# A post-norm attention and expert layer: a later product with V, fewer first loads, earlier clears, gates by reciprocal, a bound from the gate's norm, one round of prefixes

### What does this kernel compute?

```python
# x: 16 batches x 256 tokens x 128 columns; 16 heads of 8 columns; latent of 32
q = x @ Wq + bq
latent = x @ Wl + bl
k = latent @ Wk + bk
v = latent @ Wv + bv
scores = einsum('bihd,bjhd->bhij', q, k) * 8 ** -0.5
out = einsum('bhij,bjhd->bihd', softmax(scores), v) @ Wo + bo
x = layernorm(x + out)

xt = x.reshape(4096, 128)
S = sigmoid(xt @ Wg).T              # 8 experts x 4096 tokens
G, I = top_k(S, 1024)               # each expert takes 1024 tokens
hid = gelu(einsum('ekh,ehf->ekf', xt[I], W1) + b1)
out = (einsum('ekf,efh->ekh', hid, W2) + b2) * G[..., None]
x = layernorm(x + zeros.at[I].add(out))
```

### What does the change do?

There are seven edits.

1. **Steps.** `PV_STEP` goes from (16, 18) to (17, 19), the `max` job from 4g + 5 to 4g + 6, the copy of the output (`O_STEP`) from 31 to 32. Every product with V now ends an odd step, and every job begins an even one.
2. **First loads.** Lanes 1 to 3 of the first pair are stacked for both sides at once (9 transfers of 512 columns in place of 18 of 256), after the load of the second pair's input and the four rows of -1. Lane 0 of side 0 is shared by ACT (one transfer) and SP (two). Four small loads (Wg, bv, bo, Wo) move from ACT's queue to SP's, where the second input load stood; the biases have two semaphores in place of one.
3. **Clears.** POOL no longer waits for the first pass; `centring` moves from DVE to POOL.
4. **Gates.** The power of -1 on POOL goes; DVE takes a reciprocal (`gate_rows`) 62 steps after the batch began, for the last two batches inside search rounds 1 and 4. POOL waits for the previous batch's gate before it overwrites `inverse`.
5. **Bound.** The search bound is made during attention from the norm of the gate's columns (jobs `bound` at step 60, POOL's `take_bound`, DVE at steps 90 to 98), in place of the five small steps after the last batch. The interval is wider, and `SEARCH_STEPS` goes from 12 to 13.
6. **Prefixes.** Both masks, above the interval and in it, are summed in one chain of PE products, and DVE makes the slots from them in three steps.
7. **b1 and the first cut.** The transpose of b1 becomes a job at step 220; the first half of the first expert's W1 is cut on POOL, behind the last batch's rows.

```diff
-SEARCH_STEPS = 12
+SEARCH_STEPS = 13
-ONCE_STEP = {"woT": 3, "wowg": 7, "bo": 11}
+ONCE_STEP = {"woT": 3, "wowg": 7, "bo": 11, "bound": 60, "b1": 220}
-PV_STEP, O_STEP, POWER_STEP = (LAG + 4, LAG + 6), 31, 56
+PV_STEP, O_STEP, POWER_STEP, GATE_STEP = (LAG + 5, LAG + 7), 32, 56, 62
+LATE_GATES = {1: BATCHES - 2, 4: BATCHES - 1}
-        at.setdefault(4 * g + 5, []).append(("max", g))
+        at.setdefault(4 * g + 6, []).append(("max", g))
...
+        def first_lane(queue, side, c, terms=(0, 2, 1)):
+            cols, lane = slice(0 if c else side * SEQ, (side + 1) * SEQ), slice(32 * c, 32 * c + 32)
+            for term in terms:
+                queue.wait_ge(first_k_cut if term == 1 else first_k_hi, side + 1)
+                queue.dma_start(k_pad[k_rows(term, c), 0, c, :, cols].bitcast(F32),
+                                (k_lo if term == 1 else k_hi)[lane, cols].bitcast(F32)
+                                ).then_inc(first_k_in[c][side], 16)
...
-            pool.wait_ge(first_full, 1)
             for c in range(LANES):
                 zero_keys(1, c)
...
                 pool.wait_ge(powered, b + 1)
+                if b:
+                    pool.wait_ge(gates_made, b)
                 g.tensor_scalar(inverse[:], neg_lg[:], 1.0, None, ALU.add).then_inc(plus_made, 1)
-                pool.wait_ge(plus_made, b + 1)
-                g.tensor_tensor(these, inverse[:].rearrange("p (t e) -> p t e", t=2),
-                                minus_one[:].rearrange("p (t e) -> p t e", t=2), ALU.pow).then_inc(gates_made, 1)
...
+            def take_bound():
+                copied_out(pool, ("bound", 0))
+                g.tensor_tensor(inverse_norm[:], norm_col[:], minus_half[:, 0:1], ALU.pow).then_inc(norm_inverted, 1)
+                pool.wait_ge(norm_inverted, 1)
+                g.tensor_tensor(bound_col[:], norm_col[:], inverse_norm[:], ALU.mult).then_inc(bound_made, 1)
...
+            pool.wait_ge(w1_hi_made, 1)
+            passed(pool, pool_waits)
+            g.tensor_tensor(w1_lo[:, 0], w1_buf[:, 0], w1_hi[:, 0].bitcast(F32), ALU.subtract).then_inc(w1_cut, 1)
...
+            def gate_rows(b):
+                dve.wait_ge(plus_made, b + 1)
+                v.reciprocal(rows[:, 2 * b:2 * b + 2, D:GATED], inverse[:].rearrange("p (t e) -> p t e", t=2)
+                             ).then_inc(gates_made, 1)
...
-            cut_w1(0, 0)
...
             for n in range(SEARCH_STEPS):
...
+                if n in LATE_GATES:
+                    gate_rows(LATE_GATES[n])
...
+            for which in range(2):
+                v.scalar_tensor_tensor(out=off_slot[:, which], in0=ps_a[:, which * NPART:(which + 1) * NPART],
+                                       scalar=-float(TOKENS), in1=masks[:, which].rearrange("p t e -> p (t e)"),
+                                       op0=ALU.add, op1=ALU.mult).then_inc(linked_step, 1)
+                dve.wait_ge(linked_step, linked.next())
+            v.scalar_tensor_tensor(out=slot[:], in0=off_slot[:, 0], scalar=float(TOKENS), in1=off_slot[:, 1],
+                                   op0=ALU.add, op1=ALU.add).then_inc(linked_step, 1)
```

200 lines of the change are left out of this document (87 added, 113 removed).

### Where does the old version spend its time?

The page is one execution under the profiler, slowest core; times in us unless marked ns, Lnnn a source line. Parts: engine busy times, 40 slices in busy tenths (PEclk is TensorE's granted clock), DMA queues, the critical chain, the costliest instruction groups (busy, mean ns, idle before and its releaser), DMA issues. The chain is left out here.

```text
span 594.1 us, 9958 instructions
## 1 busy us (share of the span) xinstructions
PE 425.1 (72%) x3381; PEld 320.0 (54%) x3381; DVE 325.0 (55%) x855; ACT 269.3 (45%) x551; POOL 334.0 (56%) x392
## 2 busy tenths in 40 slices
PE   5797999999999999999941128799827548393000
PEld 3664666766666666766520015699726548382000
DVE  4674777776767677777428888345413224131025
ACT  2263767777776767766720007433303123031007
POOL 3751444546474554544491035778878788787730
PEclk9797999999999999999975555699959688797555
DMA  3222223332333333231211000234424243233353
GB/s 81 69 55 52 52 59 87 97 82 51 75 68 84 78 73 74 50 76 42 86 43 36 0 1 25 56 83 76 78 49 68 51 76 61 46 40 28 31 159 142
DMA packets 44606, 37.71 MB, mean 63 GB/s; under 512 B 6288, under 2 KB 38640, under 8 KB 44560
## 3 DMA queue, kind: packets, MB, share of 16 engines
q1 hardware_dynamic: 32192, 28.15, 18.2%
q0 software_dynamic: 11264, 8.66, 10.9%
q10 hardware_dynamic: 1104, 0.32, 0.2%
HBM read 13.57 MB, written 10.62 MB: 41 GB/s over the span
## 5 line engine op out<-in xcount | busy, mean ns | idle before, releaser
L1193 DVE TENSOR_REDUCE row_max<-banks 128x2 f32<-128x512 f32 x256 | 172.2, 686 | 77.7 <-PE banks L954 77.0
L767 ACT ACTIVATE probs<-banks 128x512 f32<-128x512 f32 x256 | 147.8, 597 | 60.9 <-PE banks L974 58.8
L954 PE MATMUL banks<-k_pad,q_stack 96*128 96x256 f32 x512 | 128.2, 333 | 4.3 <-issue 4.1
L655 POOL DMA_INDIRECT summed<-v_flat,to_index x64 | 101.1, 1580 | 23.8 <-issue 20.8
L974 PE MATMUL banks<-q_stack,k_pad 100*128 100x256 f32 (+3 forms) x512 | 103.9, 286 | 0.2 <-DMA q_stack<-shift_t 0.2
L954 PEld LDWEIGHTS banks<-k_pad,q_stack 96*128 96x128 f32 x512 | 80.7, 195 | 37.2 <-DVE row_max L1193 20.2
L812 ACT ACTIVATE hT_flat<-banks,b_cols 128x512 f32<-128x512 f32 x64 | 42.8, 688 | 109.1 <-PE banks L1106 108.1
L991 PE MATMUL banks<-probs,v_flat 128*32 128x256 f32 x1024 | 82.5, 395 | 6.9 <-ACT probs L767 6.9
L974 PEld LDWEIGHTS banks<-q_stack,k_pad 100*128 100x128 f32 (+3 forms) x512 | 79.6, 191 | 2.6 <-ACT probs L767 1.2
L641 POOL DMA_INDIRECT v_flat<-x_table,from_index x64 | 64.6, 1009 | 24.5 <-issue 23.3
L1121 PE MATMUL banks<-w_buf,hT_flat 128*128 128x128 f32 x512 | 65.6, 284 | 0.9 <-ACT hT_flat L812 0.9
(11 more groups left out here) (220 smaller groups left out, 626.0 us busy)
## 6 DMA issues: line engine op xcount, KB each, us to landing
q_stack<-q_hi SPq DMA_DIRECT2D x32, 128.0 KB, 3.2
w_buf<-in_L_ffn_W SPq DMA_DIRECT2D x16, 256.0 KB, 3.3
k_pad<-k_hi SPq DMA_DIRECT2D x56, 64.0 KB
x_table<-rows SPq DMA_DIRECT2D x16, 136.0 KB, 2.8
rows<-in_L_attn_x SPq DMA_DIRECT2D x8, 256.0 KB, 2.8
q_stack<-q_lo SPq DMA_DIRECT2D x16, 128.0 KB, 3.4
summed<-rows SPq DMA_DIRECT2D x16, 128.0 KB, 2.7
hT_flat<-summed SPq DMA_DIRECT2D x4, 512.0 KB, 5.2
```

The lines of the kernel that those rows point to most:

```text
L655: g.indirect_dma_start(summed, bass.IndirectOffsetOnAxis(ap=to_index[:, side, c:c + 1], axis=0), y_out[:, side, c], None, compute_op=ALU.a ...
L767: s.activation(probs[:, h % 8], ps_second[:, h % 2], ACT.Exp, scale=SCALE).then_inc(exp_done, 1)
L954: mm = t_.matmul(ps_first[:, h % 3, i * SEQ:(i + 1) * SEQ], q_stack[0:ROWS_1, n % 2, side, t, i * P:(i + 1) * P], k_pad[0:ROWS_1, n % 2, c ...
L1193: v.tensor_reduce(row_max[:, c, 2 * t:2 * t + 2], ps_first[:, h % 3].rearrange("p (i j) -> p i j", i=2), AX, ALU.max).then_inc(first_free, 1)
```

### What were the times without the change?

| | before |
|---|---|
| median of 3 runs | 595.58 us (595.44 to 595.79) |
| profiled execution, its own time | 596.18 us |
| its span, first to last instruction | 594.1 us |
| mean granted TensorE clock | 0.842 |
| busy: PE / PEld | 425.1 us (72%) / 320.0 us (54%) |
| busy: DVE | 325.0 us (55%) |
| busy: ACT | 269.3 us (45%) |
| busy: POOL | 334.0 us (56%) |

### What was expected?

PE was taken to limit the attention and DVE the routing. The terms summed to -20.7 us, from the profiled 596.18 to 575.5; with the runs' median 0.6 lower, the forecast was 575.0 us, range 570 to 583.

### Faster or slower?

Run time went down by 3.6%.

| | before | changed |
|---|---|---|
| median | 595.54 us (4 runs, 595.44 to 595.79) | 574.01 us (4 runs, 573.39 to 575.32) |
| ratio, 95% interval | | 0.9641 (0.9623 to 0.9658) |
| profiled execution / its span | 596.18 / 594.1 us | 575.32 / 573.6 us |
| busy PE, DVE, ACT, POOL | 425.1, 325.0, 269.3, 334.0 us | 421.4, 318.6, 263.8, 289.1 us |

The forecast was 575.0 us with a range of 570 to 583. The changed kernel's own runs spread over 1.9 us; its profiled execution is its slowest run. The four runs of before beside them spread over 0.35 us, but the three sets of nine runs of before beside the experiments spread over 1.6 to 1.8 us (595.47 to 597.44 in all), so the changed kernel is not shown to scatter more than the old one. A second set of five runs of the changed kernel, beside the last experiments, gave 573.58 us (573.03 to 574.52), ratio 0.9627 (0.9614 to 0.9640).

A forecast was written before the change was run, and what follows sets the result against it.

The forecast's parts named there:

- The hole at pair 1: Attention, first passes of pair 1: earlier k loads remove PE's idle time and low clock there, -7.4 us.
- The product with V: Attention: moved behind a later second pass, the product no longer waits for an exponential, 28 waits, -6.9 us.
- The start: Before the attention's steady run: small loads moved from ACT to SP let lane 1 begin earlier, -2.0 us.
- Tail and bound: Last statistics to first search count: no POOL power in the way, bound made earlier, -5.2 us.
- The thirteenth round: Routing search: the additional round costs +2.0 us.
- The gates: Search rounds 1 and 4: two reciprocals on DVE cost +0.2 us, at most +0.4.
- Prefixes: Routing, search end to slots: reduction, copy and second round leave the chain, PE gets longer, -1.4 us.
- The cut on POOL: Early search rounds: cutting W1 on POOL costs 0, at most +1.3 us if it meets DVE's two-input operation.
- (a): Attention: the exponential stays the limit and the wait moves to a second pass; 582 us, chance 0.15.
- (b): Pair 1 and start: part of the hole stays or the start gains nothing; 578 to 584 us, chance 0.12.
- (c): Attention and start: more gain than counted, from jobs behind products or the start; 569 to 572 us, chance 0.1.
- (d): Attention: late rows of maxima stall PE at every group, slower than before; 613 us, chance 0.03.

The follow-up runs named there:

- old steps: Changed kernel with the product with V, the output copy and the row of maxima back at their earlier steps; 581.82 us, ratio 0.9756.
- old bound: Changed kernel with the largest logit found behind the last batch again and 12 search rounds instead of 13; 574.73 us, ratio 0.9633.
- late clears: Changed kernel with POOL again waiting for the first full set of inputs before clearing the keys of side 1; 573.49 us, ratio 0.9609.
- lane 1 first: Changed kernel with lane 1's k loads issued right behind the second input, ahead of the rows of minus one; 572.99 us, ratio 0.9598.
- old prefixes: Changed kernel with the prefixes in two rounds as before: rank of the ties, then selection and slots; 575.44 us, ratio 0.9649.
- gates on POOL: Changed kernel with the gates made by POOL's power again and the two reciprocals in the search left out; 575.48 us, ratio 0.9659.
- side 0 alone: Changed kernel with lane 1's side 0 loaded by itself ahead of the second input, its side 1 behind the third row of maxima; 572.73 us, ratio 0.9592.
- old loads: Changed kernel with the earlier order of the first k loads, the moved small loads staying on SP; 579.02 us, ratio 0.9711.
- transposes, x16: Changed kernel with the second input's four transposes made four times over, as unneeded work for PE; 571.46 us, ratio 0.9586.
- both, x12: Changed kernel with lane 1's loads ahead of the rows of minus one and the four transposes made three times over; 570.91 us, ratio 0.9578.
- both and five in front, x12: Changed kernel with lane 1's loads moved, the four transposes made three times, and five identity transposes before the centring product; 570.86 us, ratio 0.9583.

### Why was the prediction right, point by point?

**The hole at pair 1** (-7.4). Right: the two windows gave 5.88 + 1.84 = 7.7 us, 0.28 of it an exponential's wait that belongs to the next point. The loads did it, and the clears had no part in it. My chain of times was off in its parts. POOL had split k at 36.3 us, 1.0 earlier than I had it, while SP began to stack it at 38.98, 1.7 later; pair 1 began without a wait all the same. The clears have a part elsewhere, the 0.8 us behind g2 shown above.

**The product with V** (-6.9). Right in mechanism: 6.8 to 6.9 us in 28 waits come and go with the steps, and no wait of a second pass takes their place. The old steps cost 7.2 us in the trace and 7.8 us in the medians, so the term is a little larger than the row of waits says. (The order is as the change says, but for three jobs done once, at steps 3, 7 and 11, ahead of the first product with V: they stay odd.) Whether the rest is the place of the jobs behind a product was not tried by itself.

**The start** (-2.0). This is the term that failed. The issues went as counted: first k issue on SP 10.19, the last of lane 1 at 16.55 where I had 16.1. What failed is "the last lands 2.55 after its start". In the seven profiles in which a pass waited for this load in this place, that pass began 3.1 to 4.2 us after the issue: 16.21 to 19.32 in the second profile, 16.55 to 20.45 in the first, 16.25 to 20.42 with the old bound. The 2.55 came from a load of 32 KB at a DMA share of 0.11 (41 to 44 us in before); this one has 64 KB, as the page lists it, behind a load of 256 KB and six others. With the load moved forward it was 5.2 us, so a count of the loads ahead would not have given the time either. And what hangs on it is more than the wait itself: in all of these profiles the products from g1 to g2 are slow, 6.20 and 6.03 us in the two of the changed kernel where 3.91 is the time at 2.4 GHz, a loss of 2.1 to 2.3 us. In the kernel before the same stretch took 5.12 us at a granted 0.67, behind 0.80 us of idle time at 24.27 (PE waited for DVE's maxima), so a part of that loss was there already, hidden in a number that I did not look at. At equal steps g2 came 0.3 us later than before in the first profile and 1.6 us earlier in the second. The first of these is the wrong side of my bound of 0, by little; the time is in the range because the other terms held.

**Tail and bound** (-5.2). Right: 5.16 from the statistics to the first count. The rows of the two kernels divide it: POOL takes up the statistics 0.08 us after their end in place of 1.03 (at 307.23 in before), 0.95 us, where I had 1.05; the copy of the logits begins 0.73 us after PE's transposes do in place of 1.90, 1.17 us, since the first cut and b1 no longer stand ahead of it; and from that copy to the count it is 0.46 in place of 3.52, 3.06 us, the bound. The old bound put back cost 3.08, the same; the power put back cost 1.6, as it caught POOL at another point. **The thirteenth round** (+2.0) cost 2.03. **The gates** (+0.2) cost 0: the reciprocal of 16 columns takes 0.25 us and fits into the time in which DVE waits for PE's answer.

**Prefixes** (-1.4): 1.51 against before, 1.86 against the old form in the new kernel. **The cut on POOL** (0): it ended 0.56 us before the operation that it could have stopped. **The maxima's row**: it never held PE; the new steps lost nothing there.

**The rivals.** (a), a wait at the second pass, did not happen: L993 has no idle time in the page. (b), part of the hole or no gain at the start: its second half, no gain at the start, came in the first profile, without the 578 to 584 us that I gave it. (c), more than counted, did not come; the two versions with the wait filled and at most one load moved, 571.46 and 570.91 us, would lie in its range. (d), late rows of maxima, has no row in the trace.

**What the sum hides.** It came to -20.7, and the profiled executions differ by 20.86. So close a match is in part luck. Up to g2, at equal steps, the first profile is 0.3 us slower than before, where the start had -2.0: 2.3 us are missing. From g2 to the last y it gained 15.9 us where the two terms give 14.3. Of these, 7.4 are the hole, 7.2 the steps and 0.8 the window behind g2; 0.5 have no run of their own. From the last y to the slots it is 4.65 where the terms give 4.4, behind the slots 0.2, and around the span 0.36, for which I had nothing.

### What carries over to other kernels?

A short wait of PE at the start of a kernel, here at about 18 us, can cost more than its own length: look at the durations of the same products behind it, and compare them with a run where the wait is not there. A few matmuls that nobody needs, placed into the wait, are a cheap test for this, and here also a gain of 2.1 us. When a forecast hangs on a load's landing, do not take one row for it: give it a range. Here one and the same load took 3.1 to 4.2 us from issue to use, and 5.2 when it was issued earlier.

### What did the hardware show that I had not expected?

**The clock.** The table has every profile: PE's idle time ahead of lane 1's first pass, the time of the four transposes of the second input (ahead of that wait, 0.60 us at 2.4 GHz and 1.05 at 1.2), that of the first product of q behind it, and the way from g1 to g2.

| profile | idle us | four transposes | q | g1 to g2 |
|---|---|---|---|---|
| changed, first | 1.95 | 1.05 | 2.00 | 6.20 |
| changed, second | 1.63 | 0.60 | 2.03 | 6.03 |
| late clears | 2.06 | 0.76 | 2.00 | 5.91 |
| lane 1 first | 1.33 | 0.60 | 2.00 | 6.03 |
| old bound | 2.87 | 0.60 | 2.00 | 5.05 |
| old prefixes | 1.28 | 1.05 | 2.02 | 4.92 |
| gates on POOL | 1.47 | 1.05 | 2.00 | 4.87 |
| old steps (g2 a step earlier) | 1.37 | 1.05 | 1.91 | 4.77 |
| side 0 alone | 0.71, ahead of the transposes | 1.09 | 2.03 | 6.25 |
| old loads | none | 0.90 | 1.10 | 3.95 |
| transposes, x16 | none | 2.52 for 16 | 1.10 | 3.91 |
| both, x12 | none | 1.94 for 12 | 1.10 | 3.94 |
| both and five in front, x12 | none | 1.48 for 12 | 1.10 | 3.92 |

All nine profiles with a wait of 0.7 us or more have slow products behind it, and none of the four without one has. But it is not one story. In four of the nine the clock was up before the wait or rose just ahead of it (transposes in 0.60 or 0.76 us) and fell afterwards: in the second profile lane 1's four passes right behind the wait still go at the upper level, in 0.74 us, and from about 20.5 us on the products do not; with the old bound, behind the longest wait, those four passes are slow already, 1.22 us. In four others the clock had not risen when the wait came, and in three of these (the first profile, the old steps, the old prefixes) it is still low behind it. In the one with side 0 alone the passes ahead of the wait, the transposes and the passes behind it are all slow. The four without a wait have the clock up by about 19 us, and it stays there. What is shown is that the wait and the slow stretch come and go together, and that filling the wait removes both. It is not shown for every execution: single runs of three versions that waited in their profiles, 571.12, 570.71 and 570.27 us, are as fast as the filled ones.

**The clock's own records.** In the first profile of the changed kernel this window reads 1.00 throughout, although its first product of q took 2.00 us:

```profile
20.45:30.53 10.08, 10.06 (x36) 7.57 (x37) 6.05 (x11) 1.95 (x5) 2.17 (x6) 1.00 0.31 82
```

In the second, g1 to g2 reads 0.61 with the same duration of that product. The old steps, side 0 alone and the old prefixes read 1.00 over their slow stretch too. The Trainium skill (TensorE: Matmul & The Clock Gate, Seeing it yourself) warns that the trace's clock events can be unreliable; these profiles agree with that. Durations of like products are the safer sign.

**Landing times.** The pass that waited for one and the same load began 3.1 to 4.2 us after its issue, in seven profiles, and 5.2 us after it where the load stood earlier. What makes the difference stays open.
